# Rounding the layer-3 activations on ScalarE instead of VectorE in a four-layer conditioned transformer

**Trace summary.** One profiled execution on the slowest core, in us unless ns is written; L12 is line 12 of the kernel. 1 busy time (PEld: TensorE's weight loads), 2 busy tenths in 40 slices (PEclk: granted clock), 3 DMA queues, 4 the chain that ended last, 5 costly groups with the idle time before them and its releaser, 6 DMA issues.

```text
span 303.0 us, 4132 instructions; the slowest of 8 cores (290.4 to 303.0 us)
## 1 busy us (share of the span) xinstructions
PE 253.7 (84%) x1490; PEld 199.3 (66%) x1490; DVE 192.1 (63%) x458; ACT 127.0 (42%) x205; POOL 56.4 (19%) x61
## 2 busy tenths in 40 slices
PE   0489894899999699989999998999797899956674
PEld 0365472448789488878788985788676787742153
DVE  1967673696686772827474428686368668687843
ACT  0531013126763148354952210466583762533241
POOL 6105022137200220202000002443102102102100
PEclk9999997799999999999975557999999565597559
DMA  5999594899500530412300000031002000000001
GB/s 135 184 296 314 182 222 138 175 357 215 209 0 4 155 124 0 158 50 69 141 2 0 0 0 1 12 138 71 0 0 71 1 2 1 0 0 2 17 0 52
DMA packets 6995, 26.51 MB, mean 87 GB/s; under 512 B 1144, under 2 KB 1792, under 8 KB 5640
## 3 DMA queue, kind: packets, MB, share of 16 engines
q1 hardware_dynamic: 6848, 26.00, 29.0%
q0 software_dynamic: 128, 0.26, 0.3%
HBM read 25.47 MB, written 0.79 MB: 87 GB/s over the span
## 4 chain that ended last, share of the span: by engine, by line
PE 54%; DVE 13%; issue 11%; DMA 6%; POOL 6%; ACT 5%; SPq 2%; ACTq 0%; DVEq 0%; POOLq 0%
PE bankY L421 11%; PE bankD L421 9%; PE bankY L556 8%; PE bankS L582 7%; PE bankT L549 5%; DMA w_att<-in_w_att 4%; PE bankS L543 3%; PE bankD L543 3%; PE bankT L421 3%; DMA mods<-mod_rows 2%; POOL rstd L820 2%; DVE xm L851 2%; DVE q_max L859 1%; DVE xm L1076 1%; POOL xm L818 1%
## 5 line engine op out<-in xcount | busy, mean ns | idle before, releaser
L820 POOL TENSOR_TENSOR rstd<-var_eps,minus_half 128x2 f32<-128x2 f32 x16 | 13.9, 870 | 129.7 <-DVE var_eps L949 123.5
L556 PEld LDWEIGHTS bankY<-v_heads,probs_t 128*128 128x128 f32 x192 | 31.8, 251 | 2.3 <-DVE xm L1076 1.6
L556 PE MATMUL bankY<-v_heads,probs_t 128*128 128x68 f32 x192 | 32.6, 331 | 0.6 <-DVE xm L1076 0.5
L582 PE MATMUL bankS<-w,k_heads 128*128 128x256 f32 x128 | 30.3, 382 | 0.0
L720 ACT ACTIVATE probs<-probs 128x512 f32<-128x512 f32 x24 | 15.0, 630 | 31.2 <-DVE probs L1065 30.9
L582 PEld LDWEIGHTS bankS<-w,k_heads 128*128 128x128 f32 x128 | 23.8, 190 | 3.1 <-issue 0.2
L549 PE MATMUL bankT<-squares,probs 128*128 128x128 f32 x96 | 20.1, 347 | 4.6 <-ACT probs_t L726 2.8
L828 POOL TENSOR_TENSOR xs<-xs,mod 128x512 f32<-128x512 f32 x14 | 18.7, 1334 | 23.4 <-DVE xm L863 12.8
L549 PEld LDWEIGHTS bankT<-squares,probs 128*128 128x128 f32 x96 | 14.1, 181 | 9.3 <-issue 5.3
L421 PE MATMUL bankT<-region,silu_t 128*8 128x512 f32 (+1 forms) x36 | 15.2, 549 | 5.3 <-DMA region<-in_w_mod 4.4
L421 PE MATMUL bankY<-w_att,x_t 128*128 128x256 f32 x64 | 15.7, 388 | 2.5 <-issue 1.4
(11 more groups left out here) (193 smaller groups left out, 496.3 us busy)
## 6 DMA issues: line engine op xcount, KB each, us to landing
mod<-mods SPq DMA_DIRECT2D x14, 512.0 KB, 5.1
w<-in_w SPq DMA_DIRECT2D x4, 1024.0 KB, 17.5
region<-in_raw SPq DMA_DIRECT2D x4, 1024.0 KB, 7.2
region<-in_w_mod SPq DMA_DIRECT2D x2, 1536.0 KB, 12.9
w_att<-in_w_att SPq DMA_DIRECT2D x6, 256.0 KB, 11.7
w_att<-in_w_att SPq DMA_DIRECT2D x2, 768.0 KB, 13.8
rows<-in_rows_att SPq DMA_DIRECT2D x1, 640.0 KB, 11.2
xs<-in_x SPq DMA_DIRECT2D x2, 256.0 KB, 5.3
```

The source lines that it names most:

```text
L556: ins = nc.tensor.matmul(o[:, c * 4 * VW:(c + 1) * 4 * VW], probs_t[s][:, i % 2, c * P:(c + 1) * P], v_heads[s][:, 2 * pair:2 * pair + 2, ...
L582: ins = nc.tensor.matmul(banks[s, "S"][:, t * D:(t + 1) * D], hid[s][:, i % 2, j * GT + t * P:j * GT + (t + 1) * P], w2[l][:, f, :], start ...
L820: nc.gpsimd.tensor_tensor(rstd[s][:, :], var_eps[s][:, :], minus_half[:, :], ALU.pow).then_inc(rstd_ready[s], 1)
```

**Timings so far.**

- time, median of 3 runs: 304.92 us (303.09 to 305.23)
- span of the profiled execution, slowest core: 303.0 us (cores: 290.4 to 303.0)
- TensorE matmul busy: 253.7 us, 84%
- TensorE weight load busy: 199.3 us, 66%
- VectorE busy: 192.1 us, 63%
- ScalarE busy: 127.0 us, 42%
- GpSimd busy: 56.4 us, 19%
- chain that ended last: TensorE 54%, VectorE 13%, issue 11%, DMA 6%, GpSimd 6%, ScalarE 5%

**Computes.**

```python
def act_quant(x):
    s = 127.0 / jnp.clip(jnp.max(jnp.abs(x), axis=-1, keepdims=True), EPS)
    xq = jnp.clip(jnp.round(x * s), -128, 127) / s
    return x + lax.stop_gradient(xq - x)
def bitlinear(x, w, b):
    return act_quant(x) @ weight_quant(w).T + b
def adaln(x, c, g, w, b):
    emb = bitlinear(c[:, None, :], w, b)
    scale, shift = jnp.split(emb, 2, axis=-1)
    return rmsnorm(x, g) * (1 + scale) + shift
# layer 3
xn = adaln(x, c, g1, w_ada1, b_ada1)
qkv = bitlinear(xn, w_qkv, b_qkv)             # 16 heads of 16
o = attention(qkv)                            # softmax over the 64 tokens
x = x + bitlinear(o, w_proj, b_proj)
xn = adaln(x, c, g2, w_ada2, b_ada2)
h = jax.nn.gelu(bitlinear(xn, w_fc1, b_fc1), approximate=False)   # 1024 wide
x = x + bitlinear(h, w_fc2, b_fc2)
```

**Change tried.** VectorE still finds the largest magnitude, the step and its reciprocal, the scale. The multiply-and-add that rounds goes to ScalarE, one activation for each tile, at the same place in the list of steps; a new semaphore, `scale_ready`, tells ScalarE that a scale is there. Scales and steps get a slot for each rounding of a stream (LX, YQ, LX2, HQ) in place of a shared one. Where VectorE then multiplies the step by the weight step, it waits for its own `scale_ready`.

```diff
-        mean_sq, var_eps, rstd, q_scale, o_step = (... [P, TT] ...)
+        mean_sq, var_eps, rstd, o_step = (... [P, TT] ...)
+        q_scale = [sb(f"q_scale{s}", [P, 4, TT]) for s in R]
...
-        q_max = [sb(f"q_max{s}", [P, 3, TT]) for s in R]
-        q_step = [sb(f"q_step{s}", [P, 3, TT]) for s in R]
+        q_max = [sb(f"q_max{s}", [P, 4, TT]) for s in R]
+        q_step = [sb(f"q_step{s}", [P, 4, TT]) for s in R]
...
@@ ScalarE
+                    elif l == 3 and stage in ("LX", "YQ", "LX2", "HQ"):
+
+                        n, a, ready = {"LX": (1, xm[s], xm_ready), "YQ": (2, y[s], yq_ready), "LX2": (3, xm[s], xm_ready),
+                                       "HQ": (4 + i, hid3[s][i].unsqueeze(1), hq_ready)}[stage]
+                        act.wait_ge(scale_ready[s], n)
+                        which = n - 1 if n < 4 else 3
+                        for t in range(a.shape[1]):
+                            c = t if n < 4 else i
+                            ins = nc.scalar.activation(a[:, t, :], a[:, t, :], ACT.Identity, bias=plus_magic[:, 0:1], scale=q_scale[s][:, which, c:c + 1])
+                        ins.then_inc(ready[s], 1)
@@ VectorE
                 def quantise(s, which, a, at):
 
                     n = a.shape[1]
-                    m, sc, step = q_max[s][:, which, at:at + n], q_scale[s][:, 0:n], q_step[s][:, which, at:at + n]
+                    m, sc, step = q_max[s][:, which, at:at + n], q_scale[s][:, which, at:at + n], q_step[s][:, which, at:at + n]
                     link(nc.vector.tensor_reduce(m, a, AX.X, ALU.max, apply_absolute_value=True))
                     link(nc.vector.tensor_scalar(step, m, Q_EPS, 1.0 / 127.0, ALU.max, ALU.mult))
-                    link(nc.vector.reciprocal(sc, step))
-                    for t in range(n):
-                        ins = nc.vector.tensor_scalar(a[:, t, :], a[:, t, :], sc[:, t:t + 1], MAGIC, ALU.mult, ALU.add)
-                    return ins
+                    return nc.vector.reciprocal(sc, step)
...
-                            quantise(s, 2 * h, xm[s][:, :, :], 0).then_inc(xm_ready[s], 1)
+                            quantise(s, 2 * h, xm[s][:, :, :], 0).then_inc(scale_ready[s], 1)
                             if h:
+                                dve.wait_ge(scale_ready[s], 3)
                                 wait_drained(dve, PREP, 3, "W", 2)
...
-                        quantise(s, 1, y[s][:, :, :], 0).then_inc(yq_ready[s], 1)
+                        quantise(s, 1, y[s][:, :, :], 0).then_inc(scale_ready[s], 1)
...
-                        quantise(s, 1, hid3[s][i].unsqueeze(1), i).then_inc(hq_ready[s], 1)
+                        quantise(s, 3, hid3[s][i].unsqueeze(1), i).then_inc(scale_ready[s], 1)
                         wait_drained(dve, PREP, 3, "W", 3)
-                        link(nc.vector.tensor_scalar(q_step[s][:, 1, i:i + 1], q_step[s][:, 1, i:i + 1], w_step[:, 5:6], None, ALU.mult))
+                        dve.wait_ge(scale_ready[s], 4 + i)
+                        link(nc.vector.tensor_scalar(q_step[s][:, 3, i:i + 1], q_step[s][:, 3, i:i + 1], w_step[:, 5:6], None, ALU.mult))
```

More of the change, by code:

```diff
@@ L244, in build @@
         mean_var = [sb(f"mean_var{s}", [P, TT, 2]) for s in R]
-        mean_sq, var_eps, rstd, q_scale, o_step = ([sb(f"{n}{s}", [P, TT]) for s in R]
-                                                  for n in ("mean_sq", "var_eps", "rstd", "q_scale", "o_step"))
+        mean_sq, var_eps, rstd, o_step = ([sb(f"{n}{s}", [P, TT]) for s in R] for n in ("mean_sq", "var_eps", "rstd", "o_step"))
+        q_scale = [sb(f"q_scale{s}", [P, 4, TT]) for s in R]
         peak = [sb(f"peak{s}", [P, 2, 32]) for s in R]
@@ L269, in build @@
             [sem(f"{n}{s}") for s in R] for n in ("x_updated", "exp0_in", "exp0_out", "silu_in", "yq_ready", "gelu_out", "hq_ready"))
-        queries_ready, even_keys_ready, odd_keys_ready, values_ready, by_time_ready, x_scaled = (
-            [sem(f"{n}{s}") for s in R] for n in ("queries_ready", "even_keys_ready", "odd_keys_ready", "values_ready", "by_time_ready", "x_scaled"))
+        queries_ready, even_keys_ready, odd_keys_ready, values_ready, scale_ready, by_time_ready, x_scaled = (
+            [sem(f"{n}{s}") for s in R] for n in ("queries_ready", "even_keys_ready", "odd_keys_ready", "values_ready", "scale_ready", "by_time_ready", "x_scaled"))
         full = {k: sem(f"full{k[1]}{k[0]}") for k in banks}
@@ L1109, in _ @@
                         dve.wait_ge(bias_added[s], biases(l, 1))
-                        drain(nc.vector.scalar_tensor_tensor(out=xs[s][:, i, :], in0=bank(s, l, stage, i)[:, 0:D], scalar=q_step[s][:, 1, i:i + 1], in1=xs[s][:, i, :],
+                        drain(nc.vector.scalar_tensor_tensor(out=xs[s][:, i, :], in0=bank(s, l, stage, i)[:, 0:D], scalar=q_step[s][:, 3, i:i + 1], in1=xs[s][:, i, :],
                                                              op0=ALU.mult, op1=ALU.add), s, l, stage, i)
```

**Predicted.** No engine is full in layer 3; the fixed order of steps sets the time. Terms 3.5 + 1.25 + 1.45 + 2 + 0.45 - 0.4 = 8.2 us, less slack +7: 312 us, 80% range 307.5 to 316.

**Effect.** Run time went up by 4.0%.

With the change the kernel takes 315.5 us (median of 4 runs, 312.81 to 316.49); before, 305.08 us in the same comparison. The ratio is 1.0402, 95% interval 1.0352 to 1.0452: slower by about 12.3 us on 304.92. The profiled execution spans 314.5 us on its slowest core and 302.6 to 314.5 us over the eight. In some executions the cores of a die ran at a lower clock and took longer; the ratio leaves these out, so it is not the ratio of the two medians, and where a later kernel has too few others, the stretches of layer 3 on all eight cores of its profile are read in place of its time.

What follows compares the result with a forecast made beforehand.

Steps and rivals of the forecast that it cites:

- The wait at the second norm: Stream 0's second norm, layer 3: rounding waits for VectorE's scale ahead of stream 1's copy; weighted sum 3.5 us late.
- Two evictions held up by a rounding of the MLP's hidden tile: Stream 1's evictions, layer 3, each behind a stream 0 HQ rounding on ScalarE: +1.25 us and +1.45 us.
- The roundings of the first norm: The two LX roundings, late on ScalarE behind a gelu and a copy: about 1 us lost each.
- The cost of one rounding: On ScalarE: 2 x 0.50 us for two 256-column tiles, about 1.1 us for an HQ rounding.
- some slack: Over layer 3: slack absorbs a little of the summed 8.2 us, leaving +7.
- the last rounding: Stream 1's second HQ rounding, at the end of layer 3: 0.45 us lost.
- VectorE's relief: Work taken off VectorE returns about 0.4 us where VectorE sets the pace, at stream 1's F1.

**Why the prediction had the direction right and the size too small.**

Times of a stretch below run from where VectorE starts to look for the largest magnitude of one rounding to where it does so for a later one; they are medians over the eight cores of a profiled execution unless a core is named. Clocks are the granted TensorE clock as a share of 2.4 GHz.

**The main cause.** The kernel became slower, by a ratio of 1.0402, mainly because ScalarE takes its work in one fixed order and the roundings were put into it at places where their scale is not ready, ahead of other work that is. The largest single place is stream 0's second norm (the stretch from there to the rounding of stream 1's attention output): with its rounding alone on ScalarE TensorE stood idle for 4.21 us and the stretch grew by 2.7 to 3.5 us; with all ten roundings on ScalarE and this one moved behind the copy of stream 1's attention probabilities, the stretch fell from 16.6 to 12.3 us, although the rounding itself took 1.09 us both times. With two more roundings moved behind the evictions (copies out of PSUM) that they held up, the ratio was 1.0116 (0.9969 to 1.0263); the stretches show no net gain from these two. Beside these places the two roundings of the first norm cost 1.8 us alone, the last rounding 1.1 us alone, and a lower TensorE clock on half of the cores adds about 3 us there.

**The wait at the second norm, forecast at 3.5 us: right.** In the changed kernel the stretch grew by 3.1 us; alone, by 2.7 us, or 3.5 us where the clocks come nearest. One link was not foreseen: not only the weighted sum but also the next transposes wait for that copy, as it empties their PSUM bank. Measured from the scale, the weighted sum starts 4.28 us later, and part of that is caught up.

**Two evictions held up by a rounding of the MLP's hidden tile, forecast at 1.25 and 1.45 us: the first too large, the second near.** The stretch with the second eviction grew from 7.0 to 8.7 us. That with the first grew only from 11.0 to 11.5 us, and at like clocks (0.69 and 0.70) from 11.0 to 11.3 or 11.5 us. There the eviction came 0.8 us later behind the scale (2.09 us on a core before, 2.86 us on one after), but the matmuls that use it only 0.3 us later (3.41 and 3.67 us), as on both TensorE first had eight small matmuls of 1.7 us to run.

**The roundings of the first norm, forecast at about 1 us each: right as a pair.** Alone on ScalarE they cost 1.2 and 0.6 us, 1.8 us together; the rows named for them show the price of an activation and not this wait, so the agreement is in part luck.

**The cost of one rounding: slightly too small.** Taken at 0.50 us for 256 columns and about 1.1 us for 1,024, it measured 0.594 and 1.240 us. The instruction that it was read from had one operand that is a column in memory (its bias); this one has two (scale and bias). A nearer row stood in the same trace: the activation that writes `k_heads` from `probs_t` has both operands in memory and took 593 ns for 256 columns. The Trainium skill, ScalarE: Activation LUTs, section What ACT_TABLE_LOAD costs, gives 186 ns and 0.833 ns an element, and about 93 ns for each such operand; by that an estimate for two is 585 and 1,225 ns, and the trace agrees (594 and 1,240 ns).

**The step that failed: a sum of waits alone, 8.2 us and after some slack +7, with no term for TensorE's clock.** As a cost in waits it held: in the profiled execution of the changed kernel layer 3 ran on four cores at a mean clock of 0.71 to 0.75, as before (0.71 to 0.74), and beside cores before with the same clock in the stretch ahead of the second norm it took 6.6 to 8.1 us more (88.70 to 96.15 us with TensorE busy for 68.9 and 68.0 us, for one pair). But the other four, the slowest among them, ran it at 0.64 to 0.66 and took 101.7 us, about 3 us more than the slowest of the first four (98.7 us), and no core before took more than 91.7 us. The other timed executions bear this out: over the whole program the slowest core of the changed kernel had a mean clock of 0.82 in three executions of four and 0.845 in one, that of the kernel before 0.85 to 0.87 in the five later ones between 303.0 and 306.3 us. The term most in error is the last rounding, put at 0.45 us: alone it measured 1.1 us, half of it the wait and half slower matmuls, and with all ten on ScalarE its stretch grew by 1.5 us. That the first eviction was put too high by about as much is luck that helped the sum.

**What stays open.** The time is that of the core that ends last, and when a core begins layer 3 matters as much as its length: the eight cores began it between 196.6 and 212.1 us before and between 198.7 and 210.6 us with the change, ahead of anything that was changed, and core 2 of the changed kernel has one of the longest layers 3 (101.7 us) and the shortest span (302.6 us). In the profiled executions the core that ended last went from 88.7 to 101.7 us in layer 3, 13.0 us more; 2.2 us of these are the stretch ahead of the second norm, which takes 14 or 16.4 us on different cores of either kernel. How the 12.3 us divide between waits and clock in the other executions is not shown.

**The clock.** Part of the lower clock comes with the change. For the last rounding: made by VectorE, the last stretch was 6.2 to 6.3 us on all eight cores at 1.00; made alone by ScalarE, it left TensorE waiting 1.01 us in place of 0.52, the clock of the stretch was 0.85 to 0.88 on six cores, and it took 7.3 to 7.5 us. The Trainium skill, TensorE: Matmul & The Clock Gate, Part 1, says that the granted clock is set by how busy TensorE has been of late; the lower clock behind the longer wait is in line with it. Yet with all ten roundings on ScalarE three cores kept 1.00 behind the same wait. For the first norm: in the five kernels with its rounding on ScalarE the first stretch ran at 0.85 to 0.92 on 14 of 40 cores and took 25.5 to 25.8 us in place of 24.9; in the three kernels with it on VectorE it ran at 0.95 or more on all 24. Which cores it strikes, and how much of the lower clock in the stretches between comes from the change, was not settled: the stretch ahead of the second norm shows 0.50 and 0.62 with and without it.

**VectorE's relief, 0.4 us back where it sets the pace in stream 1's MLP: small, as forecast.** The stretch between its two roundings of the hidden tile went from 7.9 to 7.7 us. The 6.1 us taken off VectorE bought nothing elsewhere while the waits stood. Where the wait is removed, the stretch of the second norm is 0.3 to 0.5 us shorter than before at like clocks (12.1 to 12.3 against 12.6 us, at 0.66 to 0.67).

**What to carry to other kernels.**

Before an operation is moved to a less busy engine, look at what stands behind its new place in that engine's order: an operation that waits there for a late input holds up every ready one behind it, and if one of these empties a buffer that a third engine needs, that engine stops too. A first estimate of the price is the start of the late input minus the start of the earliest ready work behind it, plus the operation itself, less what the third engine has to do meanwhile; the difference in the two engines' speed is the small part. Here moving one step in the list took 4.3 us out of its stretch. Where the time is that of the slowest core, read the stretches on all cores: a new wait of TensorE can cost more than its length where the clock falls behind it (0.49 us of wait cost 1.1 us), and less where the work is caught up (4.21 us cost 2.7 to 3.5 us).

**What the hardware showed that was not expected.**

- One program runs layer 3 in 96.2 us on one core and in 101.7 us on another of the same execution; the granted clock is the difference that the rows show (0.75 and 0.64 on average): the same stretch took 14.2 us at 0.62 and 16.4 us at 0.50.
- Behind a wait of TensorE that grew from 0.52 to 1.01 us, the eight matmuls that came 2.2 us later took 1.60 to 1.82 us in place of 1.03 on six cores; behind the same wait in another kernel they took 1.03 us on three cores.
